# Graph attention layer: pieces of x on ScalarE's own DMA queue and as contiguous runs, own rows transposed by TensorE

### What does this kernel compute?

```python
Wh = h @ W
s_key = Wh @ a1
s_qry = Wh @ a2
e = leaky_relu(s_qry[:, None] + s_key[None, :], negative_slope=0.2)
scores = where(adj > 0, e, -1e9)
attention = softmax(scores, axis=1)
h_prime = attention @ Wh
return layernorm(x + elu(h_prime))
```

### What does the change do?

The pieces of x become a contiguous input of their own: the host puts each piece of four blocks down as one run of 256 KB, laid out by partition. SyncE asks for the first two pieces, and ScalarE for the other 14, each right behind the mask of the block that X_PIECES names, on its own queue; the numbers there are four steps below those of SCORE_AFTER, after which VectorE scores the piece. The input xT is gone: TensorE transposes the own rows, as they lie in x_all, into two PSUM banks, ScalarE copies them to SBUF, and the queries' scores are made from there, the first half ahead of `spread(0)` and the second behind it. The matmuls on constant data at the start are fewer (WARM).

```diff
-X_PIECES = [(0, 0, 4, -1), (0, 4, 8, -1), (1, 0, 4, 1), (1, 4, 8, 2)]
-X_PIECES += [(2, 4 * k, 4 * k + 4, (6, 8, 9)[k]) for k in range(3)]
-X_PIECES += [(3, 4 * k, 4 * k + 4, 14 + 2 * k) for k in range(4)]
-X_PIECES += [(4, 4 * k, 4 * k + 4, (30, 32, 34, 36, 37)[k]) for k in range(5)]
+X_PIECES = [(0, 0, 4, -1), (0, 4, 8, -1), (1, 0, 4, 0), (1, 4, 8, 1)]
+X_PIECES += [(2, 4 * k, 4 * k + 4, (4, 6, 7)[k]) for k in range(3)]
+X_PIECES += [(3, 4 * k, 4 * k + 4, 12 + 2 * k) for k in range(4)]
+X_PIECES += [(4, 4 * k, 4 * k + 4, (28, 30, 32, 34, 35)[k]) for k in range(5)]
...
-WARM = (5, 10, 7)
+WARM = (5, 4, 4)
...
+        xt_ps = [(acc_a if in_a[0] else acc_b)[:, bank, :] for bank in (1, 3)]
...
-            def load_x(k):
+            for k in range(2):
                 c, lo, hi, _ = X_PIECES[k]
-                rows = x[START[c] * P:END[c] * P, :].rearrange("(p b) d -> p b d", p=P)
-                sp.dma_start(x_all[:, START[c] + lo:START[c] + hi, :], rows[:, lo:hi, :]).then_inc(s_x[k], 16)
-
-            load_x(0)
-            load_x(1)
-            for half in range(2):
-                q = slice(half * HQ, half * HQ + HQ)
-                sp.dma_start(xq_t[:, q], xT[:, q]).then_inc(s_xq[half], 16)
+                sp.dma_start(x_all[:, START[c] + lo:START[c] + hi, :], x[k, :, :, :]).then_inc(s_x[k], 16)
             for i in range(NB):
-                for k, (_, _, _, before) in enumerate(X_PIECES):
-                    if before == i:
-                        load_x(k)
...
             nc.scalar.activation(k_qry[:, :], k_qry_ps, ACT.Copy).then_inc(s_kqc, 1)
+            for half in range(2):
+                act.wait_ge(s_xtp, half + 1)
+                nc.scalar.activation(xq_t[:, half * HQ:half * HQ + HQ], xt_ps[half], ACT.Copy).then_inc(s_xq, 1)
+
+            def ask_for_x(i):
+                for k, (c, lo, hi, behind) in enumerate(X_PIECES):
+                    if behind == i:
+                        act.dma_start(x_all[:, START[c] + lo:START[c] + hi, :], x[k, :, :, :]).then_inc(s_x[k], 16)
...
                     masks(0, HQ, NQ).then_inc(s_mask, 1)
+                    ask_for_x(0)
...
                     masks(i).then_inc(s_mask, 1)
+                ask_for_x(i)
...
-            spread(0)
-            pe.wait_ge(s_kqc, 1)
-            for half in range(2):
-                pe.wait_ge(s_xq[half], 16)
+            def query_scores(half):
+                pe.wait_ge(s_kqc, 1)
+                pe.wait_ge(s_xq, half + 1)
                 nc.tensor.matmul(sq_ps[half], k_qry[:, :], xq_t[:, half * HQ:half * HQ + HQ],
                                  start=True, stop=True).then_inc(s_sq, 1)
+
+            pe.wait_ge(s_const, 1)
+            for half in range(2):
+                pe.wait_ge(s_x[half], 16)
+                for t in range(half * T // 2, half * T // 2 + T // 2):
+                    last = nc.tensor.transpose(xt_ps[half][:, t % (T // 2) * P:t % (T // 2) * P + P], x_all[:, t, :],
+                                               ident[:, :])
+                last.then_inc(s_xtp, 1)
+            query_scores(0)
+            spread(0)
+            query_scores(1)
             keep_warm(WARM[2])
...
+    def pieces(x_own):
+        parts = [x_own[START[c] * P:END[c] * P].reshape(P, CHUNKS[c], D) for c in range(NC)]
+        return np.ascontiguousarray(np.stack([parts[c][:, lo:hi] for c, lo, hi, _ in X_PIECES]))
...
-            "x": np.ascontiguousarray(x[order]),
-            "xT": np.ascontiguousarray(x[own].reshape(P, T, D).transpose(2, 1, 0).reshape(D, NQ)),
+            "x": pieces(x[order]),
```

More of the change, by code:

```diff
@@ L95, in tiles_of, with build @@
     return range(half * T // 2, half * T // 2 + T // 2)
-def build(nc, x, xT, adjT, W, WTa, out):
+def build(nc, x, adjT, W, WTa, out):
     F32, BF16, I32 = mybir.dt.float32, mybir.dt.bfloat16, mybir.dt.int32
@@ L202, in build @@
         s_w = sem("w_loaded")
-        s_xq = [sem(f"xT_half{half}_loaded") for half in range(2)]
+        s_xtp = sem("halves_of_own_x_transposed_in_psum")
+        s_xq = sem("halves_of_own_x_transposed")
         s_x = [sem(f"x_piece{k}_loaded") for k in range(len(X_PIECES))]
```

### What does the profiler show before the change?

How to read it: one execution, slowest core, us unless ns; L and a number is a source line. 1 busy time by engine, 2 the same in 40 slices (tenths; PEclk the granted TensorE clock), 3 DMA queues, 4 the chain that set the end, 5 groups by cost and what they waited for, 6 DMA issues and landing times.

```text
span 153.7 us, 3058 instructions; the slowest of 8 cores (150.7 to 153.7 us)
## 1 busy us (share of the span) xinstructions
PE 135.3 (88%) x1112; PEld 129.6 (84%) x1112; DVE 125.0 (81%) x303; ACT 96.6 (63%) x167; POOL 3.7 (2%) x13
## 2 busy tenths in 40 slices
PE   7987799989994979899999999999999999998500
PEld 7956799989884978899998999899999999998400
DVE  0366798689756959999989989999999999398480
ACT  3036867688347566897577788499999930640343
POOL 2000000000000000000000000000000000002030
PEclk9999999999999999999999999999999999999965
DMA  2999999999999999999999999999999720000022
GB/s 22 284 270 383 329 320 326 331 308 232 314 283 380 307 306 313 329 332 333 325 368 336 333 329 312 304 307 347 336 333 350 266 100 0 0 0 4 0 68 68
DMA packets 12687, 39.13 MB, mean 255 GB/s; under 512 B 1408, under 2 KB 2176, under 8 KB 12672
## 3 DMA queue, kind: packets, MB, share of 16 engines
q1 hardware_dynamic: 12672, 38.94, 78.3%
HBM read 38.41 MB, written 0.52 MB: 253 GB/s over the span
## 4 chain that ended last, share of the span: by engine, by line
DMA 47%; PE 23%; SPq 12%; DVE 6%; ACT 4%; issue 4%; POOL 1%; ACTq 0%; DVEq 0%; POOLq 0%
DMA adj<-adjT 47%; PE acc_a L664 18%; SPq L278 8%; PE acc_b L664 4%; SPq L261 3%; ACT mask L322 3%; DVE wts L461 2%; POOL rstd L305 1%; DVE stats L585 1%; DVE x_all L561 1%; DVE x_all L578 1%; PE acc_b L727 1%; ACT x_all L390 1%; SPq L267 1%; PE acc_b L717 1%
## 5 line engine op out<-in xcount | busy, mean ns | idle before, releaser
L322 ACT ACTIVATE mask<-adj 128x1024 bf16<-128x1024 int32 (+1 forms) x65 | 66.9, 1036 | 26.2 <-DMA adj<-adjT 25.9
L664 PE MATMUL acc_a<-z_all,wts 128*128 128x129 f32 x640 | 75.8, 277 | 5.6 <-DVE wts L453 4.2
L664 PEld LDWEIGHTS acc_a<-z_all,wts 128*128 128x128 f32 x640 | 72.9, 192 | 7.9 <-issue 6.0
L453 DVE SCALAR_TENSOR_TENSOR wts<-r,u,mask 128x1024 f32<-128x1024 f32 (+1 forms) x50 | 61.1, 1239 | 11.3 <-ACT mask L322 11.0
L664 PE MATMUL acc_b<-z_all,wts 128*128 128x129 f32 x384 | 45.7, 277 | 1.7 <-DVE wts L453 1.2
L664 PEld LDWEIGHTS acc_b<-z_all,wts 128*128 128x128 f32 x384 | 43.9, 192 | 3.4 <-issue 2.3
L339 ACT ACTIVATE z_all<-x_all,z_all 128x128 f32<-128x128 f32 x64 | 24.2, 390 | 0.0
L461 DVE SCALAR_TENSOR_TENSOR wts<-r,u,mask 128x512 f32<-128x512 f32 x32 | 21.7, 747 | 2.7 <-ACT mask L322 2.7
L431 DVE SCALAR_TENSOR_TENSOR dot<-x_all,k_key 128x128 f32<-128x128 f32 x64 | 14.7, 288 | 2.2 <-DMA x_all<-x 2.2
L378 ACT ACTIVATE s_t<-acc_b 128x256 f32<-128x256 f32 (+2 forms) x4 | 1.3, 381 | 13.4 <-PE acc_b L717 13.4
L650 PEld LDWEIGHTS acc_a<-ones 128*128 128x128 f32 x44 | 7.6, 266 | 1.5 <-DVE ones L420 1.1
(11 more groups left out here) (59 smaller groups left out, 44.8 us busy)
## 6 DMA issues: line engine op xcount, KB each, us to landing
adj<-adjT SPq DMA_DIRECT2D x64, 512.0 KB, 17.8
x_all<-x SPq DMA_DIRECT2D x16, 256.0 KB, 15.8
s_t<-xT SPq DMA_DIRECT2D x2, 256.0 KB, 6.5
out<-x_all SPq DMA_DIRECT2D x2, 128.0 KB, 2.2
out<-x_all SPq DMA_DIRECT2D x1, 192.0 KB, 2.0
wa_t<-WTa SPq DMA_DIRECT2D x1, 65.0 KB, 2.4
w_in<-W SPq DMA_DIRECT2D x1, 64.0 KB, 17.1
out<-x_all SPq DMA_DIRECT2D x1, 64.0 KB, 1.9
```

The source lines that it names most:

```text
L322: return nc.scalar.activation(mask[:, i % MASK_SLOTS, lo:hi], adj[:, i % ADJ_SLOTS, lo:hi], ACT.Relu, scale=OPEN)
L453: return nc.vector.scalar_tensor_tensor(out=wts[:, i % W_SLOTS, lo:hi], in0=r[:, lo:hi], scalar=u[:, i:i + 1], in1=mask[:, i % MASK_SLOTS, ...
L664: return nc.tensor.matmul(acc(c, t), lhs, z_all[:, j, :], start=j == START[c] and place(c, t)[1] == 0, stop=j == END[c] - 1, skip_group_ch ...
```

### How long did it take before?

| what | before |
|---|---|
| median of the runs | 155.24 us (155.02 to 155.45) |
| time of the profiled execution | 155.46 us |
| span of its slowest core (core 2) | 153.7 us |
| spans of all cores | 150.7 to 153.7 us |
| busy: PE, DVE, ACT | 135.3, 125.0, 96.6 us |
| HBM read | 38.41 MB |

### What was predicted before the run?

The prediction took the transfer of adj to bound the kernel from 16 to about 60 us, with DMA and TensorE nearly balanced after. Sum: 155.2 - 1.5 (xT) - 0.7 (contiguous pieces) = 153.0 us, range 150.8 to 155.3 us.

### Faster or slower?

Change in run time: -3.4%.

The kernel took 150.04 us (149.56 to 151.28) against 155.5 us before: a ratio of 0.9655, interval 0.9624 to 0.9686. That is 5.4 us faster and two and a half times the forecast gain of 2.2 us.

A forecast was written before the change was run, and what follows sets the result against it.

The forecast's parts named there:

- Transfers of adj bound the kernel until about 60 us: From 16 to about 60 us DMA engines always busy, TensorE has gaps; from 60 us on the two nearly balanced.
- Contiguous pieces give 0.7 us in the mean, since packets stay at 2 KB: Contiguous pieces might mend the dip to 246 GB/s from 40 to 44 us; given 0.7 us in the mean.
- Dropping xT gives 1.5 us: xT's 512 KB ahead of all adj in the queue, 1.5 us at 341 GB/s; each later block arrives that much earlier.
- r starts 0.5 us later than at 9.98 us: At the start, spread(0) waits behind the first half's scores; r some 0.5 us later, first product later than 12.21 us likewise.
- four transposes: Transposing a half of x on TensorE ahead of the queries' scores: near 1 us, by the pairs of 128-wide matmuls.
- Later gaps absorb a change at the start: The mask wait at the first product shrinks, and later gaps absorb the rest of the later start.
- The way to slower: Pieces behind a deep adj queue come over 8 us after asking; VectorE waits or ScalarE stands in issues: about 158 us.
- ScalarE's issues: ScalarE issues 14 transfers at near 0.5 us each; busy 6.62 of 10 us, so they fit.

### Why the prediction missed: the layout was given 0.7 us and is worth 3.8

The main cause of the 5.4 us is the layout of x. It is loaded in 16 pieces of four blocks each. Before, a piece of chunk 3 (16 of the 64 blocks of keys) was 128 rows of 2 KB that stood 8 KB apart, and while its four pieces (1 MB) were in flight the busy DMA engines moved 269 GB/s on the slowest core, where the changed kernel moved 331, and the parts of each block of adj began to land far apart. With those four pieces alone as contiguous runs, and all else as before, the kernel went from 155.66 to 151.34 us; with all pieces contiguous and nothing else changed, from 155.19 to 151.39 us.

How this costs time can be read from the landings. The traces show each load's landing in 16 steps, as many as the core has DMA engines, and ScalarE can use a block of adj only at the last of them. Times of the steps in us, in the mean of the eight cores and of blocks 20 to 63, with the time of the same execution:

| kernel | first step | last step | apart | time |
|---|---|---|---|---|
| before | 84.9 | 91.9 | 7.0 | 155.46 |
| before, rows of chunk 3 at 8.5 KB | 83.7 | 89.1 | 5.4 | 153.19 |
| before, chunk 3 contiguous | 84.7 | 88.2 | 3.5 | 151.24 |
| before, all pieces contiguous | 85.2 | 88.2 | 3.0 | 151.42 |
| changed | 83.3 | 86.6 | 3.3 | 150.04 |
| changed, all pieces strided | 83.4 | 89.7 | 6.3 | 154.10 |
| changed, xT loaded | 84.3 | 88.2 | 3.9 | 151.71 |
| changed, all pieces asked for by SyncE | 83.4 | 86.3 | 3.0 | 149.13 |

The time follows the last step: in all eight it is 62.8 to 64.4 us more. In the kernel before, the steps are 2.6 us apart for blocks 4 to 12 in the mean of the cores, grow apart while the pieces of chunk 3 are in flight, to 7.1 us at block 24, and don't close up again. With chunk 3 contiguous the first steps come at the same time within 0.2 us and the last ones 3.7 us earlier.

Step by step:

- **Transfers of adj bound the kernel until about 60 us.** Right. TensorE made as many matmuls as before up to 32 us and 54 records more from 32 to 64 us (284 against 230 on the slowest cores), about 5.9 us of a full TensorE; behind 64 us there is no gain.
- **Contiguous pieces give 0.7 us in the mean, since packets stay at 2 KB.** This is the step that failed. The size of the packets stayed, and the rate and the landings changed all the same; with contiguous pieces alone the kernel was 3.8 us faster. The rate before, 246 GB/s from 40 to 44 us beside 341 from 70 to 80 us, was read rightly as the place, but only as a chance of a gain. Bytes don't give the size of the term either. The mean rates of eight cores in three windows of 4 us from 32 to 44 us (251, 302 and 266 GB/s, against 342, 333 and 296 with contiguous pieces) are 0.61 MB, 1.8 us at 340 GB/s. In the next 8 us the kernel before moved 345 and 366 GB/s against 303 and 325 and made up over half of that, so that 0.28 MB or 0.8 us is left. The rest is that whole blocks landed later, by the steps that had drifted apart.
- **Dropping xT gives 1.5 us.** Right in the mechanism, and no run shows the size to be wrong. With contiguous pieces on SyncE's queue the kernel took 151.39 us with xT and 149.41 us with the transposes, 2.0 us (1.2 to 2.3 between single runs); loading xT again in the changed kernel cost 2.6 us, give or take 1. From the kernel before to the changed one the first steps of the blocks of adj come 1.6 us earlier.
- **r starts 0.5 us later than at 9.98 us.** Wrong in its sign. r started at 8.73 us and the first product at 10.89 us instead of 12.21. The first piece of x was there at 5.13 us, not at 6.55, and four transposes took 0.60 us where near 1 us was reckoned.
- **Later gaps absorb a change at the start.** Right, and it worked against the gain. VectorE waited 2.70 us at 17.45 us for a piece on ScalarE's queue, TensorE stood 2.82 us, and at 32 us the records were 151 against 150.
- **The way to slower: the pieces on their own queue come over 8 us after they are asked for, and VectorE waits in several chunks.** The first half came true: a median of 8.2 us from issue to landing. VectorE waited long for one such piece alone, that of chunk 1, and it cost no 158 us, since the wait fell into a stretch bound by adj. With the pieces back on SyncE's queue the kernel took 149.41 us, ratio 0.962 (0.9576 to 0.9665) beside 0.9655 (0.9624 to 0.9686): the queue gained nothing. ScalarE's issues took 0.33 to 0.58 us each on the slowest core, where near 0.5 us was reckoned. The Trainium skill, page "DMA: Bandwidth & Descriptors", section "Issuing engines are not separate DMA queues", says that transfers started on several engines share the same 16 DMA engines and only save issuing time; these two times agree with it.

With the strides put back into the changed kernel it took 153.79 us instead of 150.04. Here two things run side by side: the blocks of adj land 3.1 us later, and TensorE had lost 24 records in the mean of the cores before 32 us, 2.6 us of a full one, to a later start, a longer wait for the first piece of chunk 1 and a granted clock of 0.71 from 20 to 24 us in the mean of the cores, against 0.88. The run confirms that the layout matters, but doesn't show by which of the two.

As to the 8 KB between rows: padding those rows to 8.5 KB, as strided as before, brought 323 GB/s for 269 from 32 to 44 us and 153.17 us for 155.66. So the distance itself, and not only being strided, is the likely cause of 2.5 of the 4.3 us. The Trainium skill, page "DMA: Bandwidth & Descriptors", section "Latency and other measured facts", tells of rates that fall in copies whose rows stand a large power of two apart, 512 KiB and more, and advises a pad of a few KiB or contiguous tiles. The runs here agree in direction at 8 KB, where a pad of 512 B already helped.

Three things stay open. Why the steps of a load drift apart beside these pieces, and stay apart, isn't shown: the traces don't say which DMA engine made which step. The padded chunk 3 was also a tensor of its own, and the same with 8 KB kept was not run, so a part of the 2.5 us can be where it lies in memory. And other distances were not varied one by one: with chunk 3 contiguous, the 4, 6 and 10 KB of the other chunks in SyncE's queue cost nothing beside the kernel with all pieces contiguous (151.34 and 151.39 us).

### What carries over to other kernels?

Where the DMA engines bind, look for windows in which they are fully busy and the GB/s fall, and name the transfers in flight there; the same packet size is no reason to expect nothing. Don't size such a term by the missing bytes alone: ask when each block lands as a whole, since its user waits for the last part. Here the bytes that were still missing 8 us behind the dip were worth 0.8 us, and the blocks landed whole 3.7 us later. Prepare the inputs so that each transfer is one contiguous run, or at least so that its rows don't stand 8 KB apart. A gain or a loss at the start counts only if no later stretch is bound by something that it doesn't move.

### What did the runs show of the hardware?

- Four loads of 128 rows of 2 KB that stood 8 KB apart, 1 MB among the loads of adj, went with 269 GB/s for 12 us on a core that had moved 337 in the 20 us before. With 8.5 KB between the rows it was 323, in contiguous runs 332.
- Beside the loads at 8 KB the 16 steps in which a 512 KB load lands went from 2.6 us apart (blocks 4 to 12) to 7.1 (block 24), and were 7.0 apart in the mean of blocks 20 to 63. It was 5.4 us with 8.5 KB and 3.5 us with contiguous runs.
- A 256 KB load on ScalarE's own queue landed a median of 8.2 us after it was asked for, on SyncE's queue among the loads of adj 15.8 us.
- TensorE's granted clock fell to 0.50 (1.2 GHz) from 20 to 24 us after an idle time of 3.63 us in the changed kernel with strided x. In the changed kernel the idle times at that place were 2.59 to 3.26 us: after 3.01, 3.13 and 3.26 us the clock from 20 to 24 us was 0.64 to 0.73 on three cores, and after 3.01 and 3.16 us it stayed at 1.00 on two others. So the length of the idle time alone doesn't tell which cores fall.
